# A soft decision tree behind a recurrent tower: decisions ahead of the sorting, four masked copies, twelve places

## What was changed

The five decisions that a token needs for the masks (two for the group, three for one of eight buckets in it) are now taken for the token where it stands, before the sorting, and the buckets are sorted along with the sample: `xt` holds the high part twice, the low part, and two copies of the one-hot bucket. Tiles go by pairs (1, 2), (3, 4), (0, 5); output layer, normalization and turning of the first pair are put into turns 38 to 44 of the third pass, parts of the second pair too. The masks come from the bucket: four copies (two pairs) for each chunk. Products fill 12 places in two halves of six; the tile's path scores come from the same copies, and the last two decisions only choose coefficients. Biases (values times 256, high and low) are rows of `comb`, multiplied by the sorted buckets. The branch stands at the end of the kernel, with a second copy of the tree in it. `stay_awake` is gone but for the run at the start. The node weights are loaded by level and sibling.

```diff
-PLACES = 16
+SIDES, COPIES = 2, 4
+BUCKETS = SIDES * COPIES
+PLACES, A_PLACES = 12, 6
+BATCHES = ((1, 2), (3, 4), (0, 5))
+FC_AT, TURNED_AT, SCORED_AT = (38, 43), (42, None), (44, None)
+ROWS_GAPS = (((39, 0), (39, 1), (40, 0), (40, 1), (41, 0), (41, 1)), ((44, 0), (44, 1), (45, 1)))
...
+        def choose_bucket(eng, link, s, batch, by):
...
+            link(eng.tensor_tensor(in_2[:, at, :], group[:, js, :].rearrange("p t g -> p (t g)").unsqueeze(2).broadcast_to(
+                [P, 2 * GROUPS, 2]), way_g[:, at, 0, :], ALU.mult))
...
+            link(eng.tensor_tensor(pair, eights[:, :, 0:2, :], eights[:, :, 2:4, :], ALU.add))
+            for half in range(2):
+                cols = slice(3 * CH + 32 * half, 3 * CH + 32 * half + BUCKETS)
+                last = eng.tensor_tensor(xt[:, js, cols], pair[:, :, 0, :], pair[:, :, 1, :], ALU.add)
...
+            def sorted_rows(s, c):
+
+                here = slice(c * CSLOTS, (c + 1) * CSLOTS)
+                dve.wait_ge(s["sorted_done"], c + 1)
+                v.tensor_copy(xb[:, here], p_sort[c][:, 512:512 + CSLOTS]).then_inc(s["xb_ready"], 1)
+                for side in range(SIDES):
+                    last = v.tensor_copy(xs[side * CH:(side + 1) * CH, 1, here], p_sort[c][0:CH, 512:512 + CSLOTS])
...
+            gather(s, 0)
+            for i in range(SLOT_TILES):
+                bring_back(s, i)
+                if i % CHUNK and i < 2 * CHUNK:
+                    mask_x(s, i // CHUNK + 1, i % CHUNK - 1)
+                if i % CHUNK == 0:
+                    path_ways(s, i // CHUNK)
+                if i in POOL_SUMS:
+                    for half in range(2):
+                        weigh(s, 0, i, half)
+                else:
+                    weigh_and_sum(s, 0, i, i // CHUNK)
+            outputs(s, 0)
...
-            def stay_awake(n, bank, moving):
-
-                for _ in range(n):
-                    shared(bank, ident_h[:, :], moving, start=True)
...
+            def upper_products(s, i, group_of):
...
+                for k in range(COPIES):
+                    if k % 2 == 0:
+                        pe.wait_ge(s["x_masked"], 2 * c + k // 2 + 1)
+                    for place, at in ((M1, group_of[i] + BLOCK_AT[1, 0]), (M2, group_of[i] + BLOCK_AT[2, k // 2]),
+                                      (M3, group_of[i] * 2 + (BLOCK_AT[3, k % 2] + k // 2))):
+                        for xh, wh in ((0, 0), (0, 1), (1, 0)):
+                            last = shared(z[:, place * CH:(place + 1) * CH], x_mask[c][:, k, xh, cols],
+                                          w2_p[:, bass.ds(at, 1), wh, :])
+                last.then_inc(s["y_done"], 1)
+
+            def lower_products(s, i, group_of):
...
+                for k in range(COPIES):
+                    four = bass.ds(group_of[i] * 4 + (BLOCK_AT[4, 0] + k), 2, step=BLOCK_AT[4, 1] - BLOCK_AT[4, 0])
+                    for xh, wh in ((0, 0), (0, 1), (1, 0)):
+                        shared(z[:, 0:2, :], x_mask[c][:, k, xh, cols], w2_p[:, four, wh, :])
+                    for d5 in range(2):
+                        five = bass.ds(group_of[i] * 8 + (BLOCK_AT[5, d5] + 2 * k), 2)
+                        for xh, wh in ((0, 0), (0, 1), (1, 0)):
+                            last = shared(z[:, 2 + 2 * d5:4 + 2 * d5, :], x_mask[c][:, k, xh, cols], w2_p[:, five, wh, :])
+                last.then_inc(s["y_done"], 1)
+
+            def path_scores(s, run, c, group_of):
...
+                for i in range(c * CHUNK, (c + 1) * CHUNK):
+                    z, cols = p_sc[:, i * PLACES:(i + 1) * PLACES], slice(i % CHUNK * P, (i % CHUNK + 1) * P)
+                    shared(z, xb[:, i * P:(i + 1) * P], comb[:, :, bass.ds(group_of[i] + B_COLS, 1)].rearrange(
+                        "p n a -> p (n a)"), start=(i == 0))
+                    for k in range(COPIES):
+                        for xh, wh in ((0, 0), (0, 1), (1, 0)):
+                            last = shared(z, x_mask[c][:, k, xh, cols], w1s[wh][:, bass.ds(group_of[i], 1), k, :].rearrange(
+                                "p a n -> p (a n)"))
...
+                sort(s, run, 1)
+                spread(s, 0)
+                spread(s, 1)
+                for i in range(SLOT_TILES):
+                    top_products(s, i, group_of)
+                    if i == 0:
+                        sort(s, run, 2)
+                    upper_products(s, i, group_of)
+                    if i % CHUNK == 0:
+                        path_scores(s, run, i // CHUNK, group_of)
+                    lower_products(s, i, group_of)
...
+            tree(ends[0], 0)
 
             pe.wait_ge(s_more, 1)
             passes = pe.value_load(more[0:1, 0:1], min_val=0, max_val=SEG)
             with pe.If(passes):
```

More of the change, by code:

```diff
@@ L72 @@
 ROUND = 1.5 * 2 ** 23
[L76 to L81, removed]
-PLACES = 16
[L84 to L96, removed]
+KEEPS = 2
+WEIGHED = 3
+UNSORT_LAG = 2
 AWAKE_FIRST = 95
-AWAKE = [6, 4, 3, 7, 9, 0, 2]
-SCORE_TILES = 5
 def packed_at(sizes):
@@ L124, with w2_block @@
 assert 3 * REST_ROWS == REST
[L127 to L137, removed]
+def w2_block(at):
+    return [block for block, first in BLOCK_AT.items() if first <= at][-1]
 TAP_PARTS = (slice(0, KQ), slice(KQ, 2 * KQ))
@@ L373, in _ @@
                              bp_rest[:, half, :]).then_inc(s_rows, 16)
[L374 to L377, removed]
-            for half in range(2):
-                tiles = slice(half * TILES // 2, (half + 1) * TILES // 2)
-                sp.wait_ge(s_out, half + 1)
+            for dup in range(2):
+                sp.dma_start(w2t_f[dup * CH:(dup + 1) * CH, :, :], w2_top).then_inc(s_w2top, 16)
@@ new lines, in _ @@
+            node_bias_rows(slice(0, B_COLS), b2_rows)
+            with nc.allow_non_contiguous_dma(reason="a bias of each node"):
+                node_bias_rows(slice(B_COLS, B_PLACE), b1_rows)
+            sp.wait_ge(s_bp, 1)
+            for half in range(2):
+                for place in range(PLACES):
+                    sp.dma_start(comb[CH + 32 * half:CH + 32 * half + BUCKETS, place, :],
+                                 b_parts[place * BUCKETS:(place + 1) * BUCKETS, half, :]).then_inc(s_comb, 16)
@@ L382, in _ @@
+            s = ends[0]
+            for half, tiles in enumerate((slice(0, HALF), slice(HALF, TILES))):
+                sp.wait_ge(s["out_ready"], half + 1)
                 sp.dma_start(out[:, tiles, :], y_out[:, tiles, :]).then_inc(s_stored, 16)
@@ new lines, in _, with reciprocal_roots, ways @@
+            last.then_inc(s_w1s, 1)
+            pool.wait_ge(s_w1s, 1)
+            s = ends[0]
+            def reciprocal_roots(batch):
+                tiles = BATCH_TILES[batch]
+                pool.wait_ge(s["stats_ready"], batch + 1)
+                pool.tensor_tensor(rs[:, tiles], rs[:, tiles], mhalf[:, tiles], ALU.pow).then_inc(s["rstd_ready"], 1)
+            def ways(batch):
+                pool.wait_ge(s["ways_ready"], batch + 1)
+            reciprocal_roots(0)
+            reciprocal_roots(1)
@@ new lines, in _, with choose @@
+            ways(0)
+            choose_group(pool, link, s, 0, "pool")
+            reciprocal_roots(2)
+            ways(1)
+            choose_group(pool, link, s, 1, "pool")
+            for batch in range(2):
+                choose_bucket(pool, link, s, batch, "pool")
+            def choose(c):
+                pool.wait_ge(s["path_scores_copied"], c + 1)
+                pool.wait_ge(s["path_ways_ready"], c + 1)
+                choose_places(pool, link, s, c)
+                pool.wait_ge(s["gelu_done"], c + 1)
+                coefficients(pool, s, c)
@@ new lines, in samples_and_output, with row_statistics @@
+            def samples_and_output(s, batch):
+                tiles = BATCH_TILES[batch]
+                dve.wait_ge(s["fc_done"], batch + 1)
+                link(v.scalar_tensor_tensor(xr[:, tiles, :], p_fc[:, 0:TILES * CH].rearrange("p (t c) -> p t c", c=CH)[
+                    :, tiles, :], 1 / WSCALE, xrow[:, tiles, :], ALU.mult, ALU.add))
+            def row_statistics(batch):
+                for t in BATCHES[batch]:
+                    last = v.bn_stats(stats[:, t, :], xr[:, t, :])
+                link(last)
@@ new lines, in row_variances, with centred_rows @@
+            def row_variances(s, batch):
+                for t in BATCHES[batch]:
+                    last = v.bn_aggr(mv[:, t, :], stats[:, t, :])
+                link(last)
+                tiles = BATCH_TILES[batch]
+                v.tensor_scalar(rs[:, tiles], mv[:, tiles, 1], EPS, None, ALU.add).then_inc(s["stats_ready"], 1)
+            def centred_rows(batch):
+                tiles = BATCH_TILES[batch]
+                link(v.tensor_tensor(xn[:, tiles, :], xr[:, tiles, :], mv[:, tiles, 0:1].broadcast_to([P, 2, CH]),
+                                     ALU.subtract))
@@ new lines, in high_rows, with low_rows @@
+            def high_rows(s, batch):
+                tiles = BATCH_TILES[batch]
```

(177 more changed lines are left out.)

999 lines of the change are left out of this document (508 added, 491 removed).

## What the kernel has to compute

```python
h = conv(x)                                    # 735 tokens of 64 channels, with cos/sin(phases) weights
h = h + rnn(layernorm(h))                      # two tanh layers of 256, then a linear layer to 64
h = h + tree(layernorm(h))

def tree(x):                                   # DEPTH = 7: eight levels, 255 nodes
    current = 0
    for _ in range(DEPTH + 1):
        score = x @ w1s[current] + b1s[current]
        all_nodes.append(current); all_logits.append(score)
        current = current * 2 + (score > 0) + 1
    path_weights = gelu(abs(logits), approximate=False)
    for i in range(DEPTH + 1):
        out = out + (x @ w2s[nodes_i] + b2s[nodes_i]) * path_weights[:, i]
```

## Where the time went without the edit

| | |
|---|---|
| time, median of 3 runs | 154.94 us (154.74 to 155.26) |
| profiled execution | 154.77 us, span of the slowest core 153.1 us |
| spans of the eight cores | 145.2 to 153.1 us, granted TensorE clock 0.877 to 0.941 |
| busy in the span | PE 129.2 us, DVE 104.6 us, ACT 55.7 us, POOL 53.6 us |
| chain that ended last | PE 70%, DVE 17%, issue 4% |

### One profiled run, no edit

How to read it: one execution, slowest core, us unless ns; L and a number is a source line. 1 busy time by engine, 2 the same in 40 slices (tenths; PEclk the granted TensorE clock), 3 DMA queues, 4 the chain that set the end, 5 groups by cost and what they waited for, 6 DMA issues and landing times.

```text
span 153.1 us, 5554 instructions; the slowest of 8 cores (145.2 to 153.1 us)
## 1 busy us (share of the span) xinstructions
PE 129.2 (84%) x2282; PEld 98.1 (64%) x2282; DVE 104.6 (68%) x278; ACT 55.7 (36%) x186; POOL 53.6 (35%) x118
## 2 busy tenths in 40 slices
PE   5959159979999989860799997999999999995981
PEld 5959049869999989750254542143667677884671
DVE  3395769955888878446519669845438986749762
ACT  3635125644767656520022636422226435000000
POOL 7330299830000000000300003000737898988830
PEclk9999965986999999997589999555589999999689
DMA  5894999400000000000000000000000000000001
GB/s 64 209 254 101 307 278 309 159 9 4 4 4 4 4 4 4 4 4 9 4 4 0 0 0 0 4 0 0 0 0 4 0 2 4 0 4 0 0 4 51
DMA packets 4099, 6.96 MB, mean 45 GB/s; under 512 B 1511, under 2 KB 2728, under 8 KB 4072
## 3 DMA queue, kind: packets, MB, share of 16 engines
q1 hardware_dynamic: 3674, 6.56, 15.7%
q10 hardware_dynamic: 398, 0.01, 0.1%
HBM read 6.36 MB, written 0.20 MB: 43 GB/s over the span
## 4 chain that ended last, share of the span: by engine, by line
PE 70%; DVE 17%; issue 4%; POOL 2%; ACT 2%; DMA 1%; DVEq 1%; POOLq 0%
PE pairs L992 58%; PE bank L992 10%; DVE total L836 2%; DVE xp L582 2%; POOL rs L436 1%; DVE early L833 1%; DVE x_p L529 1%; DVE stats L562 1%; DMA ph<-phases_dram 1%; POOL rs L473 1%; DVE trig L516 1%; DVE xp L579 1%; ACT L884 1%; DVE mask L758 1%; DVE mv L565 1%
## 5 line engine op out<-in xcount | busy, mean ns | idle before, releaser
L992 PE MATMUL pairs<-h_hi,w_hi 128*128 128x49 f16 x492 | 35.5, 190 | 0.0
L992 PE MATMUL pairs<-w_p,w_f 128*128 x270 | 30.5, 275 | 0.0
L992 PEld LDWEIGHTS pairs<-h_hi,w_hi 128*128 128x128 f16 x492 | 26.8, 100 | 1.8 <-issue 1.1
L992 PEld LDWEIGHTS pairs<-w_p,w_f 128*128 128x128 f16 x270 | 23.5, 108 | 6.9 <-issue 3.6
L992 PE MATMUL pairs<-h_hi,w_lo 128*128 128x49 f16 x324 | 26.6, 186 | 0.5 <-issue 0.5
L908 ACT ACTIVATE h_hi<-pairs 128x98 f16<-128x98 f32 x82 | 19.8, 256 | 18.3 <-PE pairs L992 18.0
L992 PE MATMUL pairs<-h_lo,w_hi 128*128 128x49 f16 x324 | 24.0, 186 | 0.6 <-issue 0.5
L783 DVE TENSOR_TENSOR w_f<-xs,keep 128x1536 f16<-128x1536 f16 x15 | 15.7, 1069 | 7.0 <-ACT keep L950 7.0
L595 DVE TENSOR_TENSOR h_lo<-h_f,h_hi 128x98 f16<-128x98 f32 x52 | 13.6, 262 | 8.8 <-ACT h_f L910 7.6
L992 PEld LDWEIGHTS pairs<-h_hi,w_lo 128*128 128x128 f16 x324 | 19.1, 97 | 0.7 <-issue 0.6
L992 PEld LDWEIGHTS pairs<-h_lo,w_hi 128*128 128x128 f16 x324 | 18.4, 97 | 1.1 <-issue 0.6
(11 more groups left out here) (194 smaller groups left out, 232.7 us busy)
## 6 DMA issues: line engine op xcount, KB each, us to landing
w_f<-w_dram SPq DMA_DIRECT2D x4, 512.0 KB, 9.9
w_f<-w_dram SPq DMA_DIRECT2D x4, 480.0 KB, 9.1
early<-taps_dram SPq DMA_DIRECT2D x2, 256.0 KB, 5.4
early<-weights_dram SPq DMA_DIRECT2D x1, 512.0 KB, 8.1
early<-weights_dram SPq DMA_DIRECT2D x1, 384.0 KB, 7.2
early<-x_dram SPq DMA_DIRECT2D x2, 187.5 KB, 4.0
early<-weights_dram SPq DMA_DIRECT2D x1, 195.5 KB, 8.1
w2t_f<-w_top_dram SPq DMA_DIRECT2D x1, 192.0 KB, 3.8
```

The costliest lines, as they stand in the source:

```text
L992: return mm(z, w, x, start=start, stop=True, skip_group_check=True)
```

## A guess before measuring

Behind the third pass the kernel before was taken as bound by a chain, then by TensorE. The sum was 84 + 42 + 2 + 6 + 5 = 139 us, 8 times in 10 between 132 and 149 us.

## Measured

The edit cost 9.1% of the run time.

The changed kernel takes 168.08 us (median of 10 runs, 166.74 to 169.27) against 154.98 us before (10 runs, 152.83 to 156.68). It is slower by about 13 us by these medians; some runs of either kernel are longer by a lower clock on some cores, and without them it takes 1.091 times as long, 95% interval 1.080 to 1.103. The profiled execution took 166.84 us; the spans of the eight cores are 162.0 to 165.1 us at clocks of 0.857 to 0.888. The slowest core is shown, as of the kernel before. That core of before was granted 0.50 from 98 to 111 us, while cores 1 and 4, with spans of 145.2 and 145.5 us, were granted 1.00 from 100 to 120 us; against them the loss in the products is larger than the table's.

A forecast was written before the change was run, and what follows sets the result against it.

The forecast's parts named there:

- the first masked products: Ahead of the tree's products: first masked products at 84 us instead of 99.31, with the third pass lengthened by 1 us.
- the products of nine tiles: TensorE's tree products with unsorting and spreads: 4.7 us a tile, or 42 us for nine.
- the coefficients' chain: The chain of the coefficients: adds 2 us at the start.
- the end: Last sum, store and output behind the products: 6 us, as before.
- half clock: TensorE, sparse for 17 us without the AWAKE products, is granted half clock into the first tiles: 5 us more.
- The products of a tile: 88 products in about 8,000 columns instead of 33 in 6,528, at 28 to some 60 ns: 4.2 us a tile.
- The slower way that was named: Clock stays at half for all nine tiles of short matmuls: 84 + 79 + 6 = 169 us; slower had chance 0.11.

## Afterwards

### Why the prediction was wrong

The forecast was 139 us, in a range of 132 to 149, faster with a chance of 0.87; measured were 168.1 us. The sum was 84 us to the first masked products, 42 for the products of nine tiles, 2 for the coefficients' chain, 6 for the end and 5 for half clock. The slowest core took 94.5, 63.7 and 6.9 us, 165.1 in all, with nothing on its chain for the coefficients; the time of its run is 1.7 us above that span, which the sum left out. Step by step:

- **The products of a tile: the step that failed, and the main cause of the outcome.** The forecast priced the short products by the recurrence's rate (28 ns for 49 columns, up to 60 ns for 128) and came to 4.2 us a tile, 4.7 with unsorting and spreads, 42 us for nine. The stage took 63.7 us. The recurrence's products have addresses that stand in the instruction; the tree's take their weights at places that TensorE's queue works out from the tile's group, 439 register operations in that stage against 197 before, with a median of 46 ns in the records (32 ns for 36 of them) and about 85 ns each in the spacing of products of 12 columns. With the same products at fixed addresses the kernel took 143.6 us instead of 168.1, where the kernel before took 155.5 (151.5 to 157.1): the working out of addresses ahead of products too short to hide it costs about 25 us, and turns a gain of 8 to 12 us into a loss of 13. The rows add up to it: 36 products of 64 columns took 1.91 us instead of 1.05 us and 36 of 128 columns 3.00 (at full clock, in the kernel with the path scores alone at fixed addresses) instead of 2.01, which is 1.85 us a tile or an estimated 16.7 us for nine; the 39 scores of a chunk took 3.64 instead of 0.99 us, 8.0 us for three chunks; together 24.7 us. In the changed kernel itself the six tiles whose 72 masked products run in one piece took 4.5 to 5.2 us for them, and 3.06 us with fixed addresses. The Trainium skill ("Advanced Engine Details and Errata", Sequencer and Instruction Queues) says that a control instruction runs in the sequencer's microcode, and that other engine instructions can be read and queued meanwhile. The traces are in keeping with such a side-by-side: in the kernel before, 18 products of 256 columns took 2.14 us with worked-out and with fixed addresses.
- **The price of the short products without addresses was right, even cautious.** With fixed addresses they took 25 to 56 ns each, where 28 to 60 had been estimated, and the stage took 37.4 us against the 42 forecast. That kernel's 143.6 us would have lain within the forecast's range, but in part by luck: its products began at 97.0 us on the slowest core instead of 84, and the stage's 4.6 us, with the 5 us of half clock and the 2 us for coefficients that did not come, made up for most of that.
- **The path scores were taken for thin.** They were put in as 13 products a tile at the recurrence's rate, some 0.35 us. In the changed kernel they took 1.2 us a tile. With the scores' addresses alone fixed the kernel took 160.05 us.
- **The clock: expected at the wrong place, and small.** Half clock was forecast for the first tiles, for want of the unneeded products that the kernel before runs in TensorE's waits, at 5 us. It was granted ahead of the products (0.50 from 78 to 86 us), where VectorE sets the pace; filling TensorE there gave full clock and gained 0.9 us, no more than the scatter. It was granted again behind each burst of scores, and with the scores' addresses fixed the clock was 1.00 through the stage. Feeding TensorE well enough kept it awake without any unneeded product. The whole gain of that kernel, 8.0 us, is the bursts' own shortening, so the falls of the clock behind them cost next to nothing.
- **The start of the masked products: right in direction, 10.5 us late.** 84 us were forecast and 94.5 measured. The stretch from the recurrence to the masked products did shrink, from 33.7 to 21.3 us; but the recurrence ended 7.1 us later, where 1 us had been allowed. On the chain of the changed kernel the copy of the inputs' second half stood behind a wait for node weights until 25.55 us; with that wait, the clearing of the bias rows and part of the weights' splitting moved, the recurrence began at 22.38 us, and TensorE then paused until 36.64 us, so that the kernel took 167.7 us, as much as with none of it moved. The pause ended about when the loads of the node weights did; whether and how these hold TensorE is open.
- **The slower way that was named was not the one that came.** It had half clock through all nine tiles, at 84 + 79 + 6 = 169 us, where 79 is twice 37 us and 5 us more. The time came out near it by chance: the stage's mean granted clock was 0.89.

### What to carry to other kernels

A product whose operand is placed by a register has a second cost, on the queue that feeds TensorE, and it is hidden only while the stream gives the queue time enough: here one register operation every 0.19 to 0.22 us, among products of 256 columns, was hidden fully, and streams of 12 to 128 columns at full clock were held to about one every 0.14 us. Before cutting wide products with such addresses into many narrow ones, count the register operations in the stage and price the stage twice, by columns and by queue. A busy TensorE is no proof of either: compare the distance of starts with that of a stretch with fixed addresses, and make one run with the addresses fixed before tuning anything else.

### What the runs showed of the hardware

- Address work is a rate, not a delay of each product. The 36 products of 64 columns took 1.05 us behind a wait, with 8 of 15 register operations recorded before they began, and 1.91 us in the running stream, with all 14 recorded while they ran.
- Using a place that a register holds costs nothing by itself: of three products of 12 columns in the changed kernel the third, which takes its weights at the first's place, stood 0.03 us behind the second, and the others, each behind a register operation, 0.1 us.
- Half clock costs such a stream little: 36 products of 128 columns took 3.00 us at full clock and 3.82 us wholly at half. At full clock the queue's work sets the distance, for with fixed addresses they took 2.01 us; at half clock the columns do, for twice 2.01 is 4.0.
- A short VectorE conversion can be held by GpSimd. In the kernel with the first node weights prepared later, in order of time:

```profile
9.48 2.65 DVE L673 TENSOR_SCALAR wc_p<-early 128x256 f16<-128x256 f32 x1
```

```profile
9.29 2.70 POOL L536 MEMSET comb<- 128x3120 f16 x1
```

The conversion took 2.65 us and ended (at 12.13 us) just behind the clearing of the bias rows; in the kernel before, without that clearing, it took 0.29 us, and so it did where the clearing had been moved behind it. Its neighbours in other forms kept their 0.43 and 0.69 us where they met the clearing, in the kernel with all addresses fixed. The convolution began later for it on that core, without an effect on the end that a run has isolated.
